# Softmax attention layer: three of four heads turned by DVE blocks and DRAM instead of two; drains, norms and copies placed anew on ACT and POOL

## The chip, the cores and the metric

The kernel runs on one core of a Trainium2 chip. Times are device microseconds (us) of one execution. The kernel before was run three times for its median; one further execution was profiled.

## The reference, cut to what matters

The whole program is a chain of four layers on x of 8 batches x 512 positions x 512 features in fp32: two linear-attention layers, one softmax-attention layer, and a state-space layer (a front part and a long scan). Only the softmax layer (the reference's L2) is changed. For each batch it computes, with 16 heads of 32 features:

```
xn = layer_norm(x) ;  q, k, v = xn @ Wq + bq, xn @ Wk + bk, (xn @ Wv + bv) * keep
p  = softmax(q k^T + mask)          per head, 512 x 512
y  = p v ;  h = silu(layer_norm(y) * gain + shift)
x  = x + h @ Wo + bo
```

## The kernel before, in words

The layers run one after the other, with a barrier of all engines between them. The changed function is `softmax_layer` (lines 1091 to 1739). It runs 8 batches of 16 steps, 128 steps in all. A step g of a batch treats four heads (a quad, `HG = 4`) for 128 rows of queries: quad `g // 4`, row tile `g % 4`.

**One step, four heads.** PE makes the scores of four heads into four PSUM banks (`scores`, L1445), 32 rows of the array each. DVE adds the mask, takes the row's maximum and writes to SBUF (`maxima`, L1631, heads 0 and 1; `maxima_b`, L1642, heads 2 and 3). ACT takes the exponential and the row's sum (`exps`, L1343; `exps_b`, L1350). Before the product with v, the 128 x 512 probabilities have to be turned. There are two ways:

- The first two heads (`HP = 2`): PE transposes four 128 x 128 blocks into the one bank `t_bank` (`turn`, L1461), and ACT copies it to `prob_t` (`turned`, L1357). There is one bank, so the second turn of a step waits for ACT's copy of the first.
- The last two heads: DVE transposes blocks of 32 x 32 (`turn_b`, L1652) into `blocks_of(step)` (in the tile `xs`, in the last batch in `w[0]`; two halves in turn), SP stores them to DRAM (`move`, L1223, into one of three `p_d` buffers) and loads them back in another order into `prob_bt` (`move_back`, L1237, four DMAs a step; a ring of `PB_RING = 3`). These two heads run `LEAD = 3` steps ahead, so that the way through DRAM has time.

Then `values` (L1479) multiplies the turned probabilities of the step before with v, 16 matmuls, in the program of two instructions each, four heads side by side (128 rows x 32 columns of the array).

**Work around the heads.** Projections and transpositions of the neighbouring batches are dealt out to the steps as fillers (`slots`, lines 1104 to 1113), at most one in each of two places of a step: place 0 between the two turns, place 1 after the values. In batch b: K of b+1 in steps 0 to 3, Q of b+1 in steps 4 to 7, V of b+1 in 8 to 11, O (the output projection) of b-1 in 12 to 15, all in place 0, of eight instructions of 128 x 512; YT (y turned to rows) of b-1 in 1 to 4, TY (normed y turned back) of b-1 in 7 to 10, T (normed x turned) of b+2 in 12 to 15, in place 1. In the first batch there is no O, in the last one no K, Q, V and T. A filler's bank is one of two, so it waits until the filler two before it is drained. `ENGINE` (line 1099) says who drains: ACT T, K and Q; DVE YT, TY, V and O. One `silu` over all of h per batch runs on ACT after the last TY, in step 11.

**Orders written by hand.** Each engine runs its own list of instructions in order. PE, per step (lines 1497 to 1509): scores of heads 0 and 1 for step+1, scores of heads 2 and 3 for step+4, turn 0, filler of place 0, turn 1, values of step-1, filler of place 1. DVE (1681 to 1727): the two `maxima`, then `turn_b` and `maxima_b` alternating, drains of place 0, norms and statistics, `y_copy` (every fourth step: the finished quad's y out of its bank `v_bank`, L1659), drains of place 1. DVE also norms x (`normed`, L1541, steps 0 and 1), multiplies v by the mask `keep` (L1613), norms y (`y_normed`, L1591, step 6) and, in the last batch, does the norm and scale of the next layer's first batch (`front_...`). ACT (1370 to 1387): `exps` 0, `turned` 0, drains, `silu`, `turned` 1, `exps` 1, both `exps_b`, drains. POOL (1307 to 1316) makes the reciprocal roots of the norms and adds the output bias to the residual (L1297). SP (1241 to 1279) issues all DMAs in one queue: per step the store, then the loads of the step before, which wait for the store and for the values that free the ring's place (lines 1231 to 1235); besides, per batch, the store of x (step 1), the load of the next x (step 2), the load of the residual (step 3) and the mask's row.

Of the kernel before, what the change touches and what calls it, by code (L numbers as in the profile page):

```python
# [16 lines left out]
P = 128  # L17
B = 8
# [1072 lines left out]
def softmax_layer(nc, sems, d, mod_all, banks, x_in, x_out, ahead):  # L1091
# [6 lines left out]
    PT_RING, PB_RING, LEAD, HP = 2, 3, 3, HG // 2  # L1098
    ENGINE = {"YT": "dve", "T": "act", "K": "act", "TY": "dve", "Q": "act", "O": "dve", "V": "dve"}
# [4 lines left out]
    for b in range(B):  # L1104
        at = {}
        for k in range(4):
            for g, h, name, c in ((k, 0, "K", b + 1), (4 + k, 0, "Q", b + 1), (8 + k, 0, "V", b + 1), (12 + k, 0, "O", b - 1),
                                  (1 + k, 1, "YT", b - 1), (7 + k, 1, "TY", b - 1), (12 + k, 1, "T", b + 2)):
                if 0 <= c < B:
                    at[g, h] = (name, c, k)  # L1110
        for g, h in sorted(at):
            slots[b * GROUPS + g, h] = [at[g, h]]
            order.append(at[g, h])
# [18 lines left out]
    with ExitStack() as ctx:  # L1132
# [9 lines left out]
        mask_in = sb("mask_in", [P, T])  # L1142
# [6 lines left out]
        prob, prob_b = sb("prob", [P, 2 * HP, T]), sb("prob_b", [P, 2 * HP, T])  # L1149
        prob_t = sb("prob_t", [P, PT_RING, HP, TT * P])  # L1150
        prob_bt = sb("prob_bt", [P, PB_RING, 4, HP, P])
        y_t = sb("y_t", [P, DT, T])
        y, h_t = ahead["w_mod"][0][:, 0:TT, :], ahead["w_mod"][0][:, TT:ET, :]
        s_max, s_max_b = sb("s_max", [P, 2 * HP]), sb("s_max_b", [P, 2 * HP])
# [35 lines left out]
        with nc.Block() as block:  # L1190

            @block.sync
            def _(sp):
# [13 lines left out]
                def load_mask(b):  # L1207
                    sp.dma_start(mask_in[:, :], d["mask2"][b].broadcast_to([P, T])).then_inc(mask_loaded, 16)
# [9 lines left out]
                def move(step):  # L1218

                    sp.wait_ge(pb_turned, HP * (step + 1))  # L1220
# [7 lines left out]
                def move_back(step):  # L1228
# [7 lines left out]
                    for j in range(4):  # L1236
                        sp.dma_start(prob_bt[j * 32:(j + 1) * 32, step % PB_RING, :, :, :].rearrange("c i u n -> c i (u n)"),  # L1237
                                     moved[:, j * 256:(j + 1) * 256].rearrange("(i c) x -> c i x", i=4)
# [14 lines left out]
                for step in range(STEPS):  # L1253
# [5 lines left out]
                    if g == 0 and b + 1 < B:  # L1259
                        sp.wait_ge(mask_ready, b + 1)  # L1260
# [6 lines left out]
                    if g == 2 and b + 3 == B:  # L1267
# [14 lines left out]
            def _(pool):  # L1282
# [1482 lines left out]
```

## Time and profile before

| what | value |
|---|---|
| time of the three runs shown | 5375.7, 5373.41, 5370.2 us; median 5373.41 |
| the profiled execution's own time | 5372.22 us |
| its span | 5370.4 us |
| busy share of the span | PE 97%, DVE 79%, ACT 55%, POOL 54% |
| the softmax layer in it | about 1334 to 2313 us from the span's start |

The span goes from the first instruction to the last; a run's own time has a little around it. PE is the matmul engine and PEld its weight load, DVE the vector engine, ACT the scalar engine, POOL the GpSimd, SP the queue that issues DMAs. A busy engine has an instruction in flight. Matmuls overlap, and their modelled ends reach past the start of the next one; the distance from start to start is the time that one takes. A profile line such as "L1461 ... x1024 | 162.7, 282 | 36.1 <-ACT ..." names a line of the kernel, what it writes and reads, how often, the busy time, the mean of one in ns, and the idle time ahead of it with what ended it.

### The profile page before, as it was taken

How to read it: one execution, taken by the hardware profiler on the slowest of the kernel's cores; microseconds unless marked ns; L12 is line 12 of the kernel's file. 1: busy time of each engine (PE TensorE's matmuls, PEld its weight loads, DVE VectorE, ACT ScalarE, POOL GpSimd, SP SyncE). 2: the span in 40 equal slices, each digit the busy share in tenths (PEclk: the TensorE clock that was granted, in tenths of full speed). 3: DMA queues.
4: the chain of work that ended last, by engine and by line, in shares of the span. 5: the costliest groups of instructions: out<-in, count | busy, mean ns of one | idle time of the engine just before them, and what ended most of it. 6: DMA issues, size and time to landing. Idle time of an engine off the chain costs nothing.

```text
span 5370.4 us, 134609 instructions
## 1 busy us (share of the span) xinstructions
PE 5188.2 (97%) x56814; PEld 3089.2 (58%) x56814; DVE 4238.0 (79%) x6022; ACT 2928.1 (55%) x4944; POOL 2897.5 (54%) x948
## 2 busy tenths in 40 slices
PE   8899989998999999789999999999999999999999
PEld 3555545554455555444455666666666666666665
DVE  1466646664577777745499999999999999999997
ACT  0122222222466666612477777777777677776774
POOL 0011101110000000034499999999999999999997
PEclk9999999999999999989999999999999999999999
DMA  7222222222455554556411112111121111211111
GB/s 248 96 73 67 65 77 59 68 67 79 156 167 183 192 179 168 169 175 209 146 53 34 53 63 71 59 40 55 65 71 51 47 55 65 69 43 50 63 61 37
DMA packets 328126, 503.46 MB, mean 94 GB/s; under 512 B 47577, under 2 KB 189786, under 8 KB 317290
## 3 DMA queue, kind: packets, MB, share of 16 engines
q1 hardware_dynamic: 324642, 489.73, 27.8%
q8 instruction: 436, 7.14, 0.5%
q10 hardware_dynamic: 2896, 5.34, 0.3%
q14 instruction: 152, 1.25, 0.1%
HBM read 314.16 MB, written 142.00 MB: 85 GB/s over the span
## 4 chain that ended last, share of the span: by engine, by line
POOL 23%; PE 22%; DVE 3%; issue 3%; ACT 0%; POOLq 0%; DVEq 0%; ACTq 0%
POOL sc_state L2282 20%; PE wide L2450 8%; PE wide L2466 7%; PE wide L2423 5%; DVE sc_state L2607 3%; PE wide L2478 1%; POOL sc_diag L2249 1%; POOL sc_y_sum L2259 1%; PE wide L2430 1%; PE wide L2405 0%; POOL sc_resid L2269 0%; POOL sc_o_gated L2266 0%; PE wide L2486 0%; DVE sc_y_sum L2585 0%; ACT sc_decay L2384 0%
## 5 line engine op out<-in xcount | busy, mean ns | idle before, releaser
L2282 POOL TENSOR_TENSOR sc_state<-sc_state,sc_c_rows 128x2048 f32<-128x2048 f32 x512 | 2331.2, 4567 | 125.6 <-DVE sc_state L2607 124.4
L2607 DVE TENSOR_TENSOR_SCAN sc_state<-sc_decay,wide 128x512 f32<-128x512 f32 x2048 | 2336.2, 1200 | 31.3 <-PE wide L2450 24.2
L2450 PEld LDWEIGHTS wide<-sc_diag,sc_du_t 64*64 64x64 f32 x32768 | 1047.9, 133 | 525.9 <-issue 346.0
L2450 PE MATMUL wide<-sc_diag,sc_du_t 64*64 64x128 f32 x32768 | 1218.8, 272 | 18.4 <-DVE sc_state L2607 17.9
L2466 PE MATMUL wide<-sc_state,half 64*64 64x512 f32 x8192 | 1198.1, 591 | 2.5 <-POOL sc_state L2282 2.1
L2384 ACT ACTIVATE sc_decay<-sc_delta,neg_a 128x512 f32<-128x512 f32 x1024 | 723.6, 718 | 452.4 <-DVE sc_state L2607 447.4
L2384 ACT ACTIVATE sc_decay<-sc_delta_x,neg_a 128x512 f32<-128x512 f32 x1024 | 710.1, 717 | 286.8 <-DVE sc_state L2607 282.6
L2466 PEld LDWEIGHTS wide<-sc_state,half 64*64 64x64 f32 x8192 | 405.7, 133 | 162.9 <-issue 128.3
L2423 PE MATMUL wide<-set 128*128 128x512 f32 x1024 | 476.1, 608 | 0.0
L751 POOL TENSOR_SCALAR l_rstd<-l_mv 128x4 f32<-128x4 f32 x16 | 3.8, 234 | 564.6 <-DVE l_mv L948 564.6
L2423 PEld LDWEIGHTS wide<-set 128*128 128x128 f32 x1024 | 185.1, 191 | 208.7 <-issue 208.7
L1291 POOL TENSOR_SCALAR l_rstd<-l_mv 128x4 f32<-128x4 f32 x9 | 2.3, 257 | 488.2 <-DVE l_mv L1535 485.1
L1631 DVE CUSTOM_DVE_ANT_0 l_prob<-wide,l_mask_add 128x512 f32<-128x512 f32 x256 | 166.6, 688 | 101.6 <-PE wide L1445 101.6
L1461 PEld LDWEIGHTS wide<-ident,l_prob 128*128 128x128 f32 x1024 | 116.5, 142 | 198.5 <-issue 124.9
L542 PE MATMUL wide<-ahead_w,l_h_t 128*128 128x512 f32 x512 | 227.2, 602 | 1.7 <-ACT l_h_t L788 1.7
L533 PE MATMUL wide<-l_xn_t,ahead_x_wk 128*128 128x512 f32 x512 | 224.3, 596 | 1.9 <-issue 1.9
L542 PE MATMUL wide<-ahead_w,l_xn_t 128*128 128x512 f32 x512 | 222.5, 592 | 1.0 <-PEq L84 1.0
L542 PE MATMUL wide<-ahead_xn_wq,l_xn_t 128*128 128x512 f32 x512 | 222.5, 592 | 0.6 <-PEq L84 0.6
L1996 PE MATMUL wide<-fr_xn_t,fr_wx 128*128 128x512 f32 x512 | 222.8, 593 | 0.0
L1303 POOL TENSOR_SCALAR l_y_rstd<-l_y_mv 128x4 f32<-128x4 f32 x8 | 1.9, 234 | 404.4 <-DVE l_y_mv L1586 404.4
L1357 ACT ACTIVATE l_prob_t<-wide 128x512 f32<-128x512 f32 x256 | 149.6, 584 | 126.4 <-PE wide L1461 126.4
L1343 ACT ACTIVATE l_prob<-l_prob,l_s_max 128x512 f32<-128x512 f32 x256 | 184.1, 719 | 53.3 <-DVE l_s_max L1631 52.0
(258 smaller groups left out, 7490.7 us busy)
## 6 DMA issues: line engine op xcount, KB each, us to landing
l_prob_bt<-p_d SPq DMA_DIRECT2D x512, 128.0 KB
sc_c_rows<-c_d SPq DMA_DIRECT2D x64, 1024.0 KB, 4.7
p_d<-ahead_xs SPq DMA_DIRECT2D x112, 512.0 KB, 2.6
set<-wz_tiles SPq DMA_DIRECT2D x128, 256.0 KB, 2.7
x<-ahead_out SPq DMA_DIRECT2D x24, 1024.0 KB, 5.0
l_k_tm<-l_k_blocks SPq DMA_DIRECT2D x256, 64.0 KB, 2.0
ahead_x_wk<-x SPq DMA_DIRECT2D x16, 1024.0 KB, 7.4
sc_mx<-mx_d SPq DMA_DIRECT2D x64, 256.0 KB, 2.8
```

The costliest lines, as they stand in the source:

```text
L533: last = pe.matmul(bank_of(name, m)[:, :], weight[:, k, m * P:(m + 1) * P], xn_t[:, k, :], start=(k == 0), stop=(k == DT - 1))
L542: last = pe.matmul(bank_of(name, t)[:, :], src_t[:, k, t * P:(t + 1) * P], weight[:, k, :], start=(k == 0), stop=(k == DT - 1))
L1343: act.activation(prob[:, at, :], prob[:, at, :], ACT.Exp, scale=-1.0, bias=s_max[:, at:at + 1], accum_out=q_sum[b % 2][:, g % TT, h:h + 1] ...
L1357: act.activation(prob_t[:, step % PT_RING, i, :], t_bank, ACT.Copy).then_inc(pt_ready, 1)
L1631: dve.tensor_tensor_reduce(out=prob[:, at, :], in0=s_banks[i], in1=mask_add[b % 2][:, :], op0=ALU.add, op1=ALU.min, scale=-1.0, scalar=3.0e38,
L1996: last = pe.matmul(banks[6 + m % 2], wx[:, k, m * P:(m + 1) * P], xn_t[j][:, k, :], start=(k == 0), stop=(k == DT - 1))
L2282: pool.tensor_tensor(state[quad % STATES][:, :, :], state[quad % STATES][:, :, :], c_rows[(r * 4 + q) % ROWS][:, :, :], ALU.mult).then_inc ...
L2384: act.activation(decay[step % DECAYS][:, :], of[:, :], ACT.Exp, scale=neg_a[:, s, m, n:n + 1]).then_inc(decay_ready, 1)
L2423: last = pe.matmul(z_bank, w_z[slot % WZ][:, k, :], xn_t[:, k, :], start=(k == 0), stop=(k == DT - 1))
L2450: last = pe.matmul(to[cols_to, k, :, :], du_t[slot % 2][rows, k, of * 64:(of + 1) * 64], diag[r % 2][rows, c, k, :, :], start=True, stop=True)
L2466: ins = pe.matmul(acc[i][to * 64:(to + 1) * 64, :], half[g * 64:(g + 1) * 64, :], state[quad % STATES][g * 64:(g + 1) * 64, n, :], start=( ...
L2607: dve.tensor_tensor_scan(state[quad % STATES][:, step % 4, order], decay[step % DECAYS][:, order], pair[:, i, order], 0.0, ALU.mult, ALU.a ...
```

## The change

It does the following in `softmax_layer`, and widens `p_d` to 1536 columns:

- Of the four heads only the first is turned by PE and copied by ACT; three (`HB = 3`) go through DVE and DRAM. PE has one `turn` per step, DVE three `turn_b`. Stores have 768 KB, loads 4 x 192 KB.
- `PB_RING` goes from 3 to 2, so a load waits for the values one step later than before. The second half of the blocks has a tile of its own, `blocks_1`.
- TY is drained by ACT instead of DVE, and `y_copy` moves from DVE to ACT, between the second and third `exps_b`. TY sits in steps 8, 9 and 10 (its last two tiles both in step 10, one of them behind V in place 0).
- x's norm (`normed`) and the mask of v (`kept`) run on POOL.
- y's norm is split over steps 6 and 7; statistics of x move to steps 8 to 11, its load from step 2 to step 4.
- The mask is loaded straight into `mask_add` in step 1 and scaled in place in step 10; `mask_in` is gone.

The diff, cut to its core:

```diff
-    PT_RING, PB_RING, LEAD, HP = 2, 3, 3, HG // 2
-    ENGINE = {"YT": "dve", "T": "act", "K": "act", "TY": "dve", "Q": "act", "O": "dve", "V": "dve"}
+    PT_RING, PB_RING, LEAD, HB = 2, 2, 3, HG - 1
+    ENGINE = {"YT": "dve", "T": "act", "K": "act", "TY": "act", "Q": "act", "O": "dve", "V": "dve"}
...
-                                  (1 + k, 1, "YT", b - 1), (7 + k, 1, "TY", b - 1), (12 + k, 1, "T", b + 2)):
+                                  (1 + k, 1, "YT", b - 1), (min(8 + k, 10), k != 2, "TY", b - 1), (12 + k, 1, "T", b + 2)):
...
         def blocks_of(step):
 
-            home = xs if step < (B - 1) * GROUPS else w[0]
-            half = home[:, step % 2 * 2:step % 2 * 2 + 2, :].rearrange("p a n -> p (a n)")
-            return half.rearrange("p (j u n) -> p j u n", j=4, u=HP)
+            if step % 2:
+                home = blocks_1[:, :]
+            else:
+                home = (xs if step < (B - 1) * GROUPS else w[0])[:, 0:HB, :].rearrange("p a n -> p (a n)")
+            return home.rearrange("p (j u n) -> p j u n", j=4, u=HB)
...
                 def move(step):
 
-                    sp.wait_ge(pb_turned, HP * (step + 1))
+                    sp.wait_ge(pb_turned, HB * (step + 1))
...
-                    if g == 0 and b + 1 < B:
-                        sp.wait_ge(mask_ready, b + 1)
+                    if g == 1 and b + 1 < B:
+                        if b >= 1:
+                            sp.wait_ge(s_drained, b * GROUPS)
+                            sp.wait_ge(sb_drained, b * GROUPS * HB)
                         load_mask(b + 1)
...
-                    if g == 2 and b + 3 < B:
+                    if g == 4 and b + 3 < B:
                         sp.wait_ge(xn_ready, (b + 3) * TT)
                         load(b + 3)
...
+                def normed(b):
+                    pool.wait_ge(rstd_ready, b + 1)
+                    pool.wait_ge(f_full, full("T", b - 1, DT - 1))
+                    for t in range(TT):
+                        pool.tensor_scalar(xn[:, t, :], x[:, t, :], mv[:, t, 0:1], rstd[:, t:t + 1],
+                                           ALU.subtract, ALU.mult).then_inc(xn_ready, 1)
+
+                def kept(b):
+                    for k in range(TT):
+                        wait_drained(pool, "V", b, k)
+                        pool.tensor_scalar(v_tm[b % 2][:, k, :], v_tm[b % 2][:, k, :],
+                                           keep[:, b * TT + k:b * TT + k + 1], None, ALU.mult).then_inc(v_ready, 1)
+
                 norms(1)
+                normed(1)
+                kept(0)
                 norms(2)
                 for b in range(B):
+                    if b + 2 < B:
+                        normed(b + 2)
                     if b >= 1:
                         y_norms(b - 1)
                     biased(b)
+                    if b + 1 < B:
+                        kept(b + 1)
                     if b + 3 <= B:
                         norms(b + 3)
...
                 for step in range(STEPS):
                     if step + 1 < STEPS:
-                        exps(step + 1, 0)
-                    turned(step, 0)
+                        exps(step + 1)
+                    turned(step)
+                    if step + 1 + LEAD < STEPS:
+                        exps_b(step + 1 + LEAD, 0)
                     for part in slots.get((step, 0), []):
                         drain(*part)
                     if (step, 0) in silu_at:
                         silu(silu_at[step, 0])
-                    turned(step, 1)
-                    if step + 1 < STEPS:
-                        exps(step + 1, 1)
                     if step + 1 + LEAD < STEPS:
-                        exps_b(step + 1 + LEAD, 0)
                         exps_b(step + 1 + LEAD, 1)
+                    if step % TT == 0 and step >= TT:
+                        y_copy(step // TT - 1)
+                    if step + 1 + LEAD < STEPS:
+                        exps_b(step + 1 + LEAD, 2)
                     for part in slots.get((step, 1), []):
                         drain(*part)
...
+                y_copy(B * DT - 1)
                 for k in range(4):
+                    drain("TY", B - 1, k)
                     wait_drained(act, "TY", B - 1, k)
                     act.activation(h_t[:, k, :], h_t[:, k, :], ACT.Silu).then_inc(silu_ready, 1)
...
-                    turn(step, 0)
+                    turn(step)
                     for part in slots.get((step, 0), []):
                         filler(*part)
-                    turn(step, 1)
                     if step >= 1:
                         values(step - 1)
...
                     if step + 1 < STEPS:
-                        maxima(step + 1, 0)
-                        maxima(step + 1, 1)
-                    if step + LEAD < STEPS:
-                        turn_b(step + LEAD, 0)
-                    if ahead_of:
-                        maxima_b(step + 1 + LEAD, 0)
-                    if step + LEAD < STEPS:
-                        turn_b(step + LEAD, 1)
-                    if ahead_of:
-                        maxima_b(step + 1 + LEAD, 1)
+                        maxima(step + 1)
+                    for i in range(HB):
+                        if step + LEAD < STEPS:
+                            turn_b(step + LEAD, i)
+                        if ahead_of:
+                            maxima_b(step + 1 + LEAD, i)
                     for part in slots.get((step, 0), []):
                         drain(*part)
-                    if g in (0, 1) and b + 2 < B:
-                        normed(b + 2, (2 * g, 2 * g + 1))
-                    if g >= 12 and b + 3 <= B:
-                        norm_stats(b + 3, (g - 12,))
-                    if g == 15 and b + 3 <= B:
+                    if 8 <= g < 12 and b + 3 <= B:
+                        norm_stats(b + 3, (g - 8,))
+                    if g == 12 and b + 3 <= B:
                         norm_means(b + 3)
...
-                    if g == 6 and b >= 1:
-                        y_normed(b - 1)
-                    if g == 7 and b + 1 < B:
+                    if g in (6, 7) and b >= 1:
+                        y_normed(b - 1, (2 * g - 12, 2 * g - 11))
+                    if g == 10 and b + 1 < B:
                         mask(b + 1)
-                    if g % TT == 0 and step >= TT:
-                        y_copy(step // TT - 1)
```

## Rows read from the trace of the kernel before

**Rows 1.** Page, part 1: busy us, share of the span, instructions

```profile
PE 5188.2 (97%) x56814; PEld 3089.2 (58%) x56814; DVE 4238.0 (79%) x6022; ACT 2928.1 (55%) x4944; POOL 2897.5 (54%) x948
```

**Rows 2.** Windows: us, busy PE PEld DVE ACT POOL (x), PEclk, DMA share, GB/s

```profile
1478.35:1499.75 21.40, 14.98 (x206) 9.11 (x204) 17.24 (x44) 17.99 (x43) 0.00 (x0) 1.00 0.57 191
1732.40:1844.90 112.50, 112.14 (x946) 60.26 (x945) 86.25 (x210) 75.52 (x176) 7.05 (x5) 1.00 0.54 181
2172.90:2248.90 76.00, 48.36 (x613) 29.19 (x612) 67.53 (x167) 48.72 (x121) 7.44 (x5) 0.93 0.62 200
```

**Rows 3.** Windows of the value matmuls alone (line 1479)

```profile
1413.00:1478.35 65.35, 10.81 (x320) 8.13 (x320) 1.00 0.54 177
```

**Rows 4.** Waits, 1478 to 1500 us: who waited: us, times, longest

```profile
PE wide L1461 <- ACT l_prob_t L1357: 6.4, 4, 1.6
```

**Rows 5.** Timeline of PE, one step: start, us, line, count

```profile
1740.55 1.14 PE L1445 MATMUL wide<-l_k_t,l_q_t 32*128 32x512 f32 x8
1741.62 0.66 PE L1461 MATMUL wide<-ident,l_prob 128*128 128x128 f32 x4
1742.11 3.60 PE L1423 MATMUL wide<-l_xn_t,ahead_x_wk 128*128 128x512 f32 x8
1745.55 0.60 PE L1461 MATMUL wide<-ident,l_prob 128*128 128x128 f32 x4
1746.08 0.30 PE L1479 MATMUL wide<-l_prob_t,l_v_tm 128*32 128x128 f32 x2
```

**Rows 6.** Timeline of PE, a V projection followed by scores

```profile
1386.60 0.59 PE L1432 MATMUL wide<-ahead_w,l_xn_t 128*128 128x512 f32 x1
1387.12 0.70 PE L1445 MATMUL wide<-l_k_t,l_q_t 32*128 32x512 f32 x2
```

**Rows 7.** Timeline of PE, first projection of a batch

```profile
1727.42 0.66 PE L1461 MATMUL wide<-ident,l_prob 128*128 128x128 f32 x4
1728.37 0.67 PE L1423 MATMUL wide<-l_xn_t,ahead_x_wk 128*128 128x512 f32 x1 [0.29 <-ACT l_xn_t L1328]
```

**Rows 8.** Lines of DVE, one batch: busy us, mean ns, idle before

```profile
L1652 DVE STREAM_TRANSPOSE ahead_xs<-l_prob_b 128x512 f32<-128x512 f32 x32 | 22.6, 706 | 0.8 <-ACT l_prob_b L1350 0.8
...
L1631 DVE CUSTOM_DVE_ANT_0 l_prob<-wide,l_mask_add 128x512 f32<-128x512 f32 x32 | 20.8, 688 | 10.7 <-PE wide L1445 10.7
L1616 DVE TENSOR_SCALAR set<-wide,gain,shift 128x512 f32<-128x512 f32 x4 | 3.2, 808 | 3.6 <-PE wide L1416 3.6
...
L1659 DVE COPY l_y_t<-wide 128x512 f32<-128x512 f32 x4 | 2.7, 687 | 3.5 <-PE wide L1406 1.8 <-PE wide L1479 1.7
...
L1541 DVE TENSOR_SCALAR ahead_xn_wq<-ahead_x_wk,l_mv,l_rstd 128x512 f32<-128x512 f32 x5 | 2.5, 541 | 0.0
```

**Rows 9.** Lines of ACT, one batch

```profile
L1357 ACT ACTIVATE l_prob_t<-wide 128x512 f32<-128x512 f32 x32 | 18.7, 584 | 15.5 <-PE wide L1461 15.5
...
L1328 ACT ACTIVATE l_xn_t<-wide,l_cols 128x512 f32<-128x512 f32 x4 | 3.0, 762 | 0.0
```

**Rows 10.** Timeline of POOL and DVE around POOL's long addition

```profile
1769.33 4.56 POOL L1297 TENSOR_TENSOR ahead_out<-ahead_out,l_rows 128x2048 f32<-128x2048 f32 x1
...
1772.07 0.70 DVE L1652 STREAM_TRANSPOSE ahead_xs<-l_prob_b 128x512 f32<-128x512 f32 x1
1772.70 0.65 DVE L1642 CUSTOM_DVE_ANT_0 l_prob_b<-wide,l_mask_add 128x512 f32<-128x512 f32 x1
...
1773.29 2.25 DVE L1591 TENSOR_SCALAR set<-set,l_y_mv,l_y_rstd 128x512 f32<-128x512 f32 x4
```

**Rows 11.** Timeline of ACT and DVE, end of the layer

```profile
2276.55 1.28 ACT L1390 ACT_TABLE_LOAD   x1
...
2286.20 1.92 DVE L1591 TENSOR_SCALAR set<-set,l_y_mv,l_y_rstd 128x512 f32<-128x512 f32 x4 [1.47 <-POOL l_y_rstd L1305]
```

**Rows 12.** Timeline of SP, the four loads of a step

```profile
1747.28 1.74 SPq L1237 DMA_DIRECT2D l_prob_bt<-p_d  x4
```

**Rows 13.** Line 1223, the stores: us from issue to landing, 1500 to 2150

```profile
DMA to landing us min/median/max: 2.6/2.6/8.0
```

More of the change, by code:

```diff
@@ L1330, in drain @@
                         ins = act.activation(k_t[b % 2][:, k, :], f_bank(name, b, k), ACT.Identity, bias=col(BK, k))
+                    elif name == "TY":
+                        ins = act.activation(h_t[:, k, :], f_bank(name, b, k), ACT.Identity,
+                                             scale=mod_all["gain"][:, layer, k, b:b + 1],
+                                             bias=mod_all["shift"][:, layer, k, b:b + 1])
                     else:
@@ L1434, in filler, with scores @@
                     last.then_inc(f_full, 1)
-                def scores(step, i, banks_of, full_of, drained_of):
+                def scores(step, i, full_of, before):
                     b, g = step // GROUPS, step % GROUPS
                     quad, t = g // TT, g % TT
-                    if g == 0 and i % HP == 0:
+                    if g == 0 and i < 2:
                         wait_drained(pe, "K", b, DT - 1)
@@ L1442, in scores, with turn @@
                     if step > 0:
[L1443 removed]
+                        pe.wait_ge(*before)
                     head = slice(dh * i, dh * (i + 1))
[L1445 removed]
+                    pe.matmul(s_banks[i], q_t[b % 2][head, quad, t * P:(t + 1) * P], k_t[b % 2][head, quad, :],
                               start=True, stop=True).then_inc(full_of, 1)
                 def scores_a(step):
[L1449 to L1450 removed]
+                    scores(step, 0, s_full, (s_drained, step))
                 def scores_b(step):
[L1453 to L1459 removed]
+                    for i in range(HB):
+                        scores(step, 1 + i, sb_full, (sb_drained, (step - 1) * HB + i + 1))
+                def turn(step):
+                    pe.wait_ge(p_ready, step + 1)
+                    if step >= 1:
+                        pe.wait_ge(pt_ready, step)
                     for m in range(TT):
                         last = pe.transpose(t_bank[:, m * P:(m + 1) * P],
[L1462 removed]
+                                            prob[:, step % 2, m * P:(m + 1) * P], ident[:, :])
                     last.then_inc(pt_full, 1)
@@ L1535, in norm_means @@
                         dve.bn_aggr(mv[:, t, :], stats[:, t, :]).then_inc(mv_ready, 1)
-                def normed(b, ts):
-                    dve.wait_ge(rstd_ready, b + 1)
-                    dve.wait_ge(f_full, full("T", b - 1, DT - 1))
-                    for t in ts:
-                        dve.tensor_scalar(xn[:, t, :], x[:, t, :], mv[:, t, 0:1], rstd[:, t:t + 1],
-                                          ALU.subtract, ALU.mult).then_inc(xn_ready, 1)
                 def front_normed():
@@ L1663, in _ @@
                 norm_means(1)
-                normed(1, range(TT))
                 for step in range(LEAD):
-                    maxima_b(step, 0)
-                    maxima_b(step, 1)
+                    for i in range(HB):
+                        maxima_b(step, i)
                     if step >= 1:
-                        turn_b(step - 1, 0)
-                        turn_b(step - 1, 1)
+                        for i in range(HB):
+                            turn_b(step - 1, i)
                     for part in order[start - 8 + 2 * step:start - 6 + 2 * step] if step < 2 else ():
@@ L1674, in _ @@
                 norm_means(2)
-                maxima(0, 0)
-                maxima(0, 1)
-                turn_b(LEAD - 1, 0)
-                turn_b(LEAD - 1, 1)
-                maxima_b(LEAD, 0)
-                maxima_b(LEAD, 1)
+                maxima(0)
+                for i in range(HB):
+                    turn_b(LEAD - 1, i)
+                for i in range(HB):
+                    maxima_b(LEAD, i)
                 for step in range(STEPS):
@@ L1734, in _ @@
                 y_means(B - 1)
-                y_normed(B - 1)
-                for k in range(4):
-                    drain("TY", B - 1, k)
+                y_normed(B - 1, range(TT))
                 for k in range(4):
```

122 lines of the change are left out of this document (51 added, 71 removed).

## The prediction, made before the change was run

> **What bounds the kernel now.** The profiled execution took 5372.2 us, its span 5370.4; the median of the three runs shown is 5373.4, so the sum below is made against 5372.2 and stands 1.2 us under the median. I read the page first: PE is busy 97% of the span [rows 1], but that is a mean over layers, and the change touches one. So I asked for windows of the softmax layer [rows 2]. In a middle batch of 16 steps, 112.5 us, PE is busy 112.14 at full clock, with DVE at 86.25 and ACT at 75.52: what leaves PE there leaves the time, as long as DVE, next in line, is not reached. Two stretches differ: steps 12 to 15 of the first batch (21.4 us), and the first 12 steps of the last batch (76.0 us). They have no projection between the two turns, and PE is busy only 14.98 and 48.36 us. The waits say why: the second turn waits for ACT's copy of the first out of the single bank `t_bank` [rows 4].
>
> **One PE step**, row by row [rows 5]: scores at 1740.55, first turn 1741.62, projection 1742.11, second turn 1745.55, values 1746.08. From its start to the next group's, the second turn takes 0.53 us.
>
> **What the change removes from PE.** One of two turns per step, 0.53 at most; but is all of it won? Each of the eight projection matmuls ahead of the second turn takes 0.43 (3.44 / 8) to the next start; the same kind takes 0.52 (1386.60 to 1387.12) where scores, of another tile shape (32*128 against 128*128), follow directly [rows 6]. After the change the projection stands directly ahead of the values (128*32), so 0.09 comes back: I take 0.53 - 0.09 = **0.44 us per step**, and keep 0.53 as the other end. The Trainium skill, "TensorEngine Tiling (Array Packing)", Key Properties, says that changing the tiling mode drains the engine; by that rule the switch is paid by whichever 128*128 group comes last, and 0.53 would be too much; the 0.52 against 0.43 agrees.
>
> Term by term:
> - The ten full steps of the first batch (65.35 us, x320 value matmuls at 32 a step [rows 3]): 10 x 0.44 = 4.4.
> - Batches 1 to 6, six stretches like the one of 112.5 us: 16 x 0.44 = 7.0 each. Also, the first projection of a batch now starts 0.95 us after its turn (1727.42 to 1728.37 [rows 7]), where 0.49 is usual (1741.62 to 1742.11 [rows 5]), because ACT drains the last T late. ACT's queue ahead of that drain loses a copy and its wait for the second turn, so 0.46 goes. 7.5 x 6 = 45.0.
> - The 4 unfilled steps: the wait for the copy goes with the second turn. Late next is DVE: 17.24 busy [rows 2], plus 4 transposes at a pitch of 0.63 (1772.07 to 1772.70 [rows 10]), less the statistics moved to steps 8 to 11 and one `y_t` copy: about 17 of 21.4. Bounds 0 and 4.4; I take 3.5, near the DVE bound, as PE then waits for nothing within a step.
> - The last batch's first 12 steps: DVE was busy 67.53 of 76.0 [rows 2]. It gains 12 transposes (7.6) and loses three `y_t` copies and three TY drains (4.5): 70.6. At most 5.4 is won, at the other end nothing; 3 is taken, the middle. Its last 4 steps have projections: 4 x 0.44 = 1.7.
>
> **What it adds elsewhere.**
> - DVE, per batch: +16 transposes at 0.63 = 10.1; less 4 TY drains at 0.81, 4 `y_t` copies at 0.69, 4 norms and 4 mask multiplies at about 0.54, 10.3 together [rows 8]. It stays at 86 us, against a PE need of 105. In a step its seven score and transpose instructions take 4.4 us; they start 1.1 us into a PE step of 6.1, and end 0.6 us before the next.
> - ACT, per batch: -16 copies at 0.58 (9.3), +4 `y_t` copies at about 0.58, +4 TY drains at about 0.76, the price of the T drain, which has the same scale and bias out of PSUM [rows 9]. It gets 4 us lighter. A `y_t` copy now waits for the values at the end of the step, with `exps_b` of the third head queued behind it; DVE wants that one in the next step only, so this costs nothing. The last TY tile stays in step 10 and `silu` in step 11, but one or two drains (0.76 each) stand closer ahead of it, less a copy: the first O projection could be late by up to 0.9 a batch, 5 in all. Taken as 0, since `silu` has a step in hand.
> - POOL gets x's norm and v's mask, 8 instructions of 128x512. No such row exists: from below DVE's 0.54, from above a quarter of POOL's 4.56 for 2048 elements, 1.14 [rows 10]; I take 1.14, being the same engine: 9 us per batch on an engine busy 7.05 of 112.5 [rows 2]. Behind x's norm POOL has y's rstd queued, wanted in step 6, and the residual's addition; x itself is wanted 4 steps later by the x load (moved from step 2 to 4) and 12 later by T. Behind the mask, which waits for V's drains in steps 8 to 11, stands the next rstd, wanted in the next batch. Free, unless POOL is 4 steps late.
> - While POOL runs its 4.56 us addition, DVE's norm of y takes 2.25 for four [rows 10], against 1.92 alone [rows 11]. So POOL's new instructions can hold up DVE's `tensor_scalar`s, in steps 0, 6 and 10, by about 1 us; splitting y's norm over steps 6 and 7 takes as much off step 6. Neither is on PE's path: 0, the worse end in rival 5.
> - DMA: a store has 768 KB instead of 512, a load 192 instead of 128. Share 0.54 at 181 GB/s [rows 2], 20.4 MB per batch, become 28.8 MB and a share of at most 0.82 in 105 us. Not full.
> - SP's queue: the loads wait for the values one step later (ring of 2, not 3), and the next store stands behind them. After the values, four loads issue in 1.74 us, then the store [rows 12]. It lands in 2.6 (median now [rows 13]) to 3.9 us (half more bytes), so by 5.6 us; DVE overwrites that block 7.9 us after the values (a step of 6.1, scores 1.1, the first maximum 0.7). Slack 2.2 us. Landing has been up to 8.0 us [rows 13], behind a 1 MB transfer, three of which fall in a batch. I take 0.5 us per batch, 3 in all; the other end is rival 2.
> - The load of the mask and the x load wait for things done steps before; free.
> - Start: DVE has two instructions more ahead of step 0: 2 x 0.63, 1.2 (0 to 2.5). End: TY's drains and the `silu`s alternate on ACT, and the table load of 1.28 us [rows 11], today in an idle gap, falls behind the first drain: 2.5 (0 to 3.6).
>
> Sum: 4.4 + 45.0 + 3.5 + 3 + 1.7 - 3 - 1.2 - 2.5 = 50.9. 5372.2 - 50.9 = **5321 us**. Its own range is 5311 to 5333.
>
> **The rivals.**
> 1. *The turn's whole 0.53 is won.* 106 steps x 0.09 = 9.5 more: 5311, with the other terms at their better ends 5309 or less. Against it stands the 0.52 [rows 6].
> 2. *Stores late behind other transfers.* Four a batch (three of 1 MB and the mask) land after 8.0 us: 9.7 us after the values, 1.8 late, 0.6 of it covered by DVE's slack in a step: 1.2 x 4 x 6 = 29 lost instead of 3: 5347. For it the 8.0; against it the median of 2.6.
> 3. *DVE's waits stay; no change.* DVE idles 26.3 us per batch. If all of that stays, 86 + 26 = 112 and little is won but the unfilled steps: 5367. Against it: 10.7 of it is DVE waiting for the next step's scores [rows 8], which shrinks as PE gets faster.
> 4. *Slower: the late store in every step.* Place: the first transpose of a block, waiting for the store two blocks back. If loads and stores of half more bytes make every store land in 8 us, DVE is 1.2 late net per step against 0.44 won: 106 x 0.76 = 81 more, 5453. It decides from a landing of about 7.2 us on (6.2 allowed, 0.6 covered, 0.44 won). Against it: the median of 2.6 at two thirds of the bytes.
> 5. *POOL blocks DVE.* By rows: maxima and transposes beside POOL keep 0.65 and 0.70 [rows 10], so only the mask, the y norm and the reciprocal are exposed, 6 a batch at up to 1.14: 7 us of DVE per batch, with 18 free. None of it shows, or at worst half, 21 us: 5342. The Trainium skill, "SBUF — State Buffer", Who interferes with whom, says that DVE in a two-port mode and GpSimd exclude each other for a whole instruction; the 2.25 against 1.92 agrees.
>
> **Chances.** Forecast 0.70, rival 1 0.05, rivals 2 and 5 together 0.16, rival 3 0.05, rival 4 0.04. A measurement of this kernel can tell about 0.2%, 10.7 us, from no change: faster (under 5362.7) 0.91, the same 0.05, slower 0.04. The range goes from 5309, past rival 1, to 5349, past rivals 2 and 5.
>
> **What would show it.** Right: PE over 99% busy in a middle batch of 104 to 106 us, steps of 6.1 us (6.7 with a second transposition), no turn waiting for ACT's copy, DVE near 86 us a batch, the four unfilled steps near 18 us. Wrong: DVE transposes ended by a DMA (rivals 2 and 4); scores waiting for DVE's maxima throughout (rival 3); a last projection matmul of 0.43 ahead of the values (rival 1); POOL instructions far over 1.14, or the x load waiting for them; DVE's mask and y norm stretched (rival 5).

## The result and the profile after

The changed kernel takes 5380.7 us (median of 20 runs) against 5372.2 for the kernel before on the same chips: ratio 1.0016, 95% interval 1.001 to 1.0023. So it is slower by 0.1 to 0.2%, where 1% faster was forecast, and the time lies above the forecast's range. The profiled execution has a span of 5374.5 us, 4.1 above that of before.

Windows of the changed kernel, to set beside [rows 2]: ten full steps of the first batch, its four unfilled ones, a middle batch, another middle batch, the first 12 steps of the last; then four stretches of 2 us in and behind one stall (us, busy PE, PEld, DVE, ACT, POOL, granted clock, DMA share, GB/s).

```profile
1413.40:1484.60 71.20, 67.72 (x524) 31.94 (x523) 46.44 (x115) 40.79 (x98) 4.70 (x3) 0.95 0.79 233
1484.60:1504.95 20.35, 20.07 (x190) 10.41 (x189) 17.88 (x48) 15.45 (x38) 2.84 (x3) 0.92 0.96 292
1724.60:1834.35 109.75, 109.47 (x881) 54.03 (x881) 85.44 (x211) 73.98 (x168) 21.62 (x13) 1.00 0.86 262
1946.85:2062.90 116.05, 112.82 (x881) 55.28 (x880) 85.42 (x211) 74.16 (x168) 21.60 (x13) 0.97 0.81 246
2169.50:2244.80 75.30, 73.28 (x561) 36.51 (x560) 68.07 (x169) 45.20 (x110) 7.39 (x5) 0.75 0.92 282
...
1454.00:1456.00 2.00, 0.00 (x0) 0.00 (x0) 1.18 (x2) 0.00 (x0) 0.00 (x0) 1.00 0.63 223
...
1458.00:1460.00 2.00, 2.00 (x4) 0.49 (x2) 2.00 (x6) 1.66 (x6) 0.00 (x0) 0.50 1.08 297
1460.00:1462.00 2.00, 2.00 (x6) 1.25 (x6) 2.00 (x6) 0.35 (x3) 0.00 (x0) 0.50 0.56 224
...
1464.00:1466.00 2.00, 2.00 (x6) 0.76 (x4) 0.00 (x0) 0.00 (x0) 0.00 (x0) 1.00 0.00 0
```

The six middle batches, from the starts of the values, take 106.6 to 116.1 us, where 104 to 106 was expected: most are shorter than the 112.5 of before, one (116.05) is longer. The ten full steps of the first batch grew from 65.4 to 71.2. DVE's work is as forecast (85.4 a batch). What is new in these batches is time in which PE waits with nothing in flight (1454 to 1456) and, behind it, a granted clock of 0.50, the 1.2 GHz level, where the middle batch of before had a mean of 1.00 [rows 2].

The timeline of the changed kernel: first an undisturbed PE step, to set beside [rows 5], then a stall (start, us, engine, line, instruction, count, idle before it and what ended it).

```profile
1738.96 1.14 PE L1481 MATMUL wide<-l_k_t,l_q_t 32*128 32x512 f32 x8
1740.04 0.66 PE L1496 MATMUL wide<-ident,l_prob 128*128 128x128 f32 x4
1740.53 3.60 PE L1459 MATMUL wide<-l_xn_t,ahead_x_wk 128*128 128x512 f32 x8
1744.06 0.30 PE L1514 MATMUL wide<-l_prob_t,l_v_tm 128*32 128x128 f32 x1
1745.07 0.66 PE L1442 MATMUL wide<-ident,l_y_t 128*128 128x128 f32 x4
1745.66 1.14 PE L1481 MATMUL wide<-l_k_t,l_q_t 32*128 32x512 f32 x8
...
1989.31 2.66 SPq L1239 DMA_DIRECT2D l_prob_bt<-p_d  x4
1992.06 0.38 SPq L1274 DMA_DIRECT2D ahead_x_wk<-x  x1
1992.54 0.45 SPq L1225 DMA_DIRECT2D p_d<-ahead_xs  x1
...
1997.57 0.08 DVE L1651 DVE_READ_ACCUMULATOR2_ANT l_s_max<- 128x1 f32 x1
2005.17 0.71 DVE L1672 STREAM_TRANSPOSE ahead_xs<-l_prob_b 128x512 f32<-128x512 f32 x1 [7.52 <-DMA p_d<-ahead_xs]
...
2006.53 4.50 PE L1481 MATMUL wide<-l_k_t,l_q_t 32*128 32x512 f32 x6 [3.14 <-DVE l_s_max_b L1662]
```

The step is what was forecast. One turn, then the projection, then the values: 6.70 us from scores to scores with a second transposition in it, 6.10 without (before 7.13 and 6.54). The eight projection matmuls take 3.53 to the first value matmul, where they took 3.44 to the second turn: the 0.09 of the switch of tile shape, on the row.

The stall is new. SP issues a step's four loads, a 1 MB x load right behind them, and only then the store. The store's block is wanted again two steps later; it has landed at 2005.1, 12.5 us after its issue, DVE has idled 7.52, and PE's scores wait for DVE's maxima.

The stores (line 1225, 1500 to 2150 us), to set beside [rows 13]: min, median and max of one in ns, who waited (us, times), and issue to landing.

```profile
L1225 SPq DMA_DIRECT2D p_d<-l_blocks x47: 337/376/1587, 1503.1 to 2141.4; - x47
L1225 SPq DMA_DIRECT2D p_d<-ahead_xs x47: 337/376/1127, 1508.0 to 2148.1; - x47
...
  DVE l_blocks L1672: 26.8, 12
  DVE ahead_xs L1672: 20.4, 5
...
DMA to landing us min/median/max: 4.5/5.8/12.5
```

Waits in SP's queue of the changed kernel in the same stretch (us, times, longest).

```profile
SPq L1237 <- PE wide L1514: 394.2, 94, 8.7
SPq L1225 <- DVE ahead_xs L1672: 4.0, 8, 1.4
...
SPq L1224 <- DMA l_prob_bt<-p_d: 1.3, 2, 0.8
SPq L1225 <- DVE l_blocks L1672: 0.9, 3, 0.4
```

The same of the kernel before:

```profile
SPq L1223 <- DVE ahead_xs L1652: 231.4, 93, 3.2
SPq L1235 <- PE wide L1479: 181.7, 93, 2.5
```

SP now spends 394 us of 650 in the loads' wait for the values (before 182), and nearly none in the store's own wait for DVE (4.9, before 231): when the store gets its turn, its block has mostly been turned already. Its median landing is 5.8 us, where 2.6 to 3.9 was taken.

### The profile page after: what moved, and what is told of

The parts are those of the page before. It is cut to its first block, busy times and chain, and to the rows that moved or that the text cites. A ratio compares the mean times of both kernels' runs of the same rounds, so it can differ in the third digit from the quotient of the medians.

```text
span 5374.5 us, 133457 instructions
## 1 busy us (share of the span) xinstructions
PE 5212.1 (97%) x56302; PEld 3058.1 (57%) x56302; DVE 4235.5 (79%) x6026; ACT 2916.2 (54%) x4880; POOL 3006.2 (56%) x1008
## 4 chain that ended last, share of the span: by engine, by line
POOL 23%; PE 22%; DVE 3%; issue 3%; ACT 0%; POOLq 0%; DVEq 0%; ACTq 0%
POOL sc_state L2283 20%; PE wide L2451 8%; PE wide L2467 7%; PE wide L2424 5%; DVE sc_state L2608 3%; PE wide L2479 1%; POOL sc_diag L2250 1%; POOL sc_y_sum L2260 1%; PE wide L2431 1%; PE wide L2406 0%; POOL sc_resid L2270 0%; POOL sc_o_gated L2267 0%; PE wide L2487 0%; DVE sc_y_sum L2586 0%; ACT sc_decay L2385 0%
## 5 line engine op out<-in xcount | busy, mean ns | idle before, releaser
L1377 ACT ACTIVATE l_prob_b<-l_prob_b,l_s_max_b 128x512 f32<-128x512 f32 x384 | 275.2, 718 | 111.3 <-DVE l_s_max_b L1662 111.0
L1662 DVE CUSTOM_DVE_ANT_0 l_prob_b<-wide,l_mask_add 128x512 f32<-128x512 f32 x384 | 250.4, 654 | 22.7 <-PE wide L1481 22.7
L1481 PE MATMUL wide<-l_k_t,l_q_t 32*128 32x512 f32 x1024 | 221.5, 665 | 13.3 <-DVE l_s_max_b L1662 7.8
L1321 POOL TENSOR_SCALAR l_v_tm<-l_v_tm,l_keep 128x512 f32<-128x512 f32 x32 | 50.2, 1569 | 291.1 <-DVE l_v_tm L1637 291.1
L2479 PE MATMUL wide<-sc_w_out,sc_y_sum 128*128 128x256 f32 x896 | 212.0, 379 | 0.0
L830 ACT ACTIVATE l_v_tm<-l_v_tm,l_keep 128x512 f32<-128x512 f32 x64 | 45.1, 720 | 288.0 <-DVE l_v_tm L1026 288.0
```

The costliest lines, as they stand in the source:

```text
L1377: act.activation(prob_b[:, at, :], prob_b[:, at, :], ACT.Exp, scale=-1.0, bias=s_max_b[:, at:at + 1], accum_out=q_sum[b % 2][:, g % TT, h: ...
L1662: dve.tensor_tensor_reduce(out=prob_b[:, at, :], in0=s_banks[1 + i], in1=mask_add[b % 2][:, :], op0=ALU.add, op1=ALU.min, scale=-1.0, scal ...
L2479: last = pe.matmul(z_bank[:, 0:256], y_sum[b % 2][:, k, t * P:(t + 1) * P], w_out[:, k, h * 256:(h + 1) * 256], start=(k == ks[0]), stop=( ...
```

## Theories

**A**: the stores are late because of their place in SP's queue, right behind four loads that wait for the values. **B**: the bytes themselves, half more per step. **C**: DVE and POOL hinder each other, now that POOL has x's norm and v's mask. Each experiment is an edit of the changed kernel unless the text says otherwise, and is timed beside the kernel before. The slack, used from here on, is the time from a store's landing to DVE's next transposition into its block.

### 1. The stores ahead of the loads (store_first)

```
-                    if step >= 3:
-                        sp.wait_ge(pb_loaded[(step - 3) % 2], 64 * ((step - 3) // 2 + 1))
-                    sp.dma_start(d["p_d"][step % 3], ...
+                    if step >= 4:
+                        sp.wait_ge(pb_loaded[(step - 4) % 2], 64 * ((step - 4) // 2 + 1))
+                    sp.dma_start(d["p_d"][step % 4], ...
...
-                    if step >= 1:
-                        move_back(step - 1)
+                    if step >= 2:
+                        move_back(step - 2)
```

(`p_d` has four buffers, and the end of the loop two `move_back`s.) Each load still waits for the same values; only the store that stood behind it goes first. The fourth buffer by itself can give little: in the changed kernel SP waited 1.3 us in all for a free one (line 1224 above).

> The changed kernel with one thing moved: in SP's queue the loads lag the stores by two steps instead of one (p_d has four buffers), so a store no longer stands behind loads that wait for the values. Loads are issued at the same moment as in the changed kernel. Theory A (stores are late because of their place in SP's queue; DVE's first transpose of a block waits for them and PE's scores wait for DVE): landing of a store falls from a median near 5.7 us to under 4.5, DVE waits ended by a store's DMA fall from 49 us in the middle batches to under 10, time 5318 to 5335 us. Theory B (the bytes themselves are too much, whatever the order): landings stay over 5 us, time 5365 to 5385. Theory C (DVE or its sharing with POOL is the bound): landings fall, the time stays over 5355.

Measured: 5321.2 us, ratio 0.9907 [0.9891, 0.9924]. Windows of a middle batch, the unfilled steps and the last batch's first 12:

```profile
1473.50:1493.70 20.20, 18.56 (x189) 9.82 (x188) 15.68 (x44) 14.09 (x35) 2.85 (x3) 0.83 0.97 282
1704.80:1809.55 104.75, 104.65 (x881) 52.42 (x880) 86.17 (x211) 74.06 (x168) 21.61 (x13) 1.00 0.92 274
2123.05:2193.50 70.45, 65.25 (x561) 33.68 (x560) 67.79 (x169) 44.98 (x110) 7.40 (x5) 0.81 0.98 293
```

Its stores (line 1225), who waited, and landing:

```profile
  DVE ahead_xs L1672: 2.3, 2
...
DMA to landing us min/median/max: 3.3/4.1/11.0
```

Order alone makes up the whole loss: 59.5 us. The same 768 KB land in 4.1 us where no loads stand directly ahead, though the DMA engines are busier in the middle batch (a share of 0.92 against 0.86). A store is issued 3.5 us (median) after the last load; in the changed kernel it was 0.5. The trace also gives the slack (stores between 1500 and 2040 us): median 1.0 us in the changed kernel, under 0.3 in 18 of 78; 5.95 here, under 0.3 in 3 of 83. Stores behind 1 MB still take up to 11.0 us here, and it costs next to nothing: between 1500 and 2150 us DVE waited for a store twice, 2.3 us in all.

### 2. Fewer bytes, same order (fewer_bytes)

```
-                    sp.dma_start(d["p_d"][step % 3], blocks_of(step).rearrange("p j u n -> p (j u n)")
+                    sp.dma_start(d["p_d"][step % 3][:, 0:1024], blocks_1[:, 0:1024] if step % 2 else
+                                 (xs if step < (B - 1) * GROUPS else w[0])[:, 0:2, :].rearrange("p a n -> p (a n)")
...
-                        sp.dma_start(prob_bt[j * 32:(j + 1) * 32, step % PB_RING, :, :, :].rearrange("c i u n -> c i (u n)"),
-                                     moved[:, j * HB * P:(j + 1) * HB * P].rearrange("(i c) x -> c i x", i=4)
+                        sp.dma_start(prob_bt[j * 32:(j + 1) * 32, step % PB_RING, :, 0:2, :].rearrange("c i u n -> c i (u n)"),
+                                     moved[:, j * 256:(j + 1) * 256].rearrange("(i c) x -> c i x", i=4)
```

Two thirds of the blocks' bytes are moved, so that the third block head's probabilities do not reach the values; their place in `prob_bt` is set to zero once.

> The changed kernel, order of the queue as it is, but each store and each load leaves out a third of its bytes (the third of the three heads is not moved; its part of prob_bt is set to zero once, so that head's share of the result is left out). Bytes per step are those of the kernel before. Theory A: the store still stands behind the loads, so it still lands after 4 to 5 us, and after more behind a 1 MB transfer; part of the loss stays, 5335 to 5365 us. Theory B: all of the loss was bytes, so landings fall to about 2.6 and the time to 5318 to 5330. Theory C: 5365 to 5385.

Measured: 5350.0 us, ratio 0.9956 [0.9939, 0.9973]. The stores' row:

```profile
DMA to landing us min/median/max: 2.6/3.4/11.0
```

With the bytes of before in the changed order, half of the loss stays (28.8 us over experiment 1). The median landing, 3.4 us, lies under the 4 to 5 that A expected and over B's 2.6. So B has a part, but no more than a part, and A needs no more bytes to cost something.

### 3. Norm and mask back on DVE (pool_back)

```
-                    if b + 2 < B:
-                        normed(b + 2)
...
+                    if g in (0, 1) and b + 2 < B:
+                        normed(b + 2, (2 * g, 2 * g + 1))
```

(The first two lines were POOL's, the others are DVE's; the mask's multiplications follow V's drain there, as before.)

> The changed kernel with x's norm and v's mask back on DVE, where they were before. Theories A and B: POOL's instructions were off the path; DVE has 4 us more per batch but waits for stores anyway: 5370 to 5392 us. Theory C (POOL's instructions hold up DVE): at least half of the 50 us comes back, under 5355.

Measured: 5380.2 us, ratio 1.0012 [1.0002, 1.0021]: the changed kernel's time. C falls, at least as long as the stores set the pace; experiment 8 asks again with the stores on time.

### 4. The kernel before with a ring of two (ring2_before)

```
-    PT_RING, PB_RING, LEAD, HP = 2, 3, 3, HG // 2
+    PT_RING, PB_RING, LEAD, HP = 2, 2, 3, HG // 2
```

> The kernel before with its ring of loaded probabilities cut from 3 to 2 and nothing else. Theory A: SP's loads wait for the values one step later and the next store is issued behind them, so the landing of a store rises from a median of 2.6 us to 4 or more with the bytes unchanged; DVE has 26 us idle per batch, so the time rises little, 5372 to 5390 us. Theory B: landings stay at 2.6 to 3 us, 5370 to 5376.

Measured: 5384.9 us, ratio 1.0024 [1.0014, 1.0033]. Waits of this kernel, SP's and DVE's:

```profile
SPq L1235 <- PE wide L1479: 416.1, 92, 7.9
...
DVE ahead_xs L1652 <- DMA p_d<-ahead_xs: 17.3, 9, 3.7
```

Its stores:

```profile
DMA to landing us min/median/max: 3.2/3.6/10.6
```

The ring alone, with nothing else of the change, brings the waits and costs 12 us: the landing goes from 2.6 [rows 13] to 3.6, over what B expected and under the 4 of A, and the slack by the trace from 9.1 to 4.0 us. In the changed kernel it is 1.0; the other 3.0 go with the rest of the change.

### 5. The 1 MB transfers in four pieces each (spread)

```
-                    if g == 1 and b >= 2:
-                        store(b - 2)
-                    if g == 4 and b + 3 < B:
...
+                    if g < 4 and b >= 2:
+                        store_piece(b - 2, g)
+                    if 4 <= g < 8 and b + 3 < B:
+                        load(b + 3, (g - 4,))
```

(The residual's four pieces come in steps 8 to 11, in the last batch in steps 4 to 7.)

> The changed kernel with its order in SP's queue kept, but each 1 MB transfer of a batch (x load, residual, x store) cut into four of 256 KB, one a step over 12 of the 16 steps. If a store is late enough to cost only where a 1 MB transfer stands ahead of it, the long steps of the middle batches (7.4 to 15 us) go and the time falls to 5325 to 5340 us. If the place behind the four loads is enough by itself, the stores stay late in many steps and it stays at 5365 us or over. If the sum of bytes in a step decides, the wait is spread over more steps and it comes to 5345 to 5365 us.

Measured: 5389.9 us, ratio 1.0033 [1.0022, 1.0044]. By the numbers that would have been the place alone. But the waits show a cost of the edit's own:

```profile
DVE l_stats L1576 <- DMA ahead_x_wk<-x: 6.8, 1, 6.8
```

This is one batch (1676 to 1708 us). Between 1500 and 2150 us there are five such waits, 32.4 us, and the first batch has one more of 7.1. DVE's row statistics start in step 8 and waited for all pieces, and SP issues the last one a step late. The run decides nothing; experiment 9 repeats it.

### 6. Both (first_and_spread)

Experiments 1 and 5 together.

> Both: the loads lag the store by two steps, as in the first experiment, and the 1 MB transfers are cut into 256 KB pieces. The first experiment left single late steps (7.06 in one batch, 8.65 where another begins) worth about 4 us in all. If those too were 1 MB transfers, 5314 to 5320 us; if they have another cause, the same as the first experiment within 4 us. If smaller pieces in more steps disturb stores that were on time, 5325 us or over.

Measured: 5324.0 us, ratio 0.9913 [0.9896, 0.9929], the same as experiment 1: batches 2 to 5 of 104.6 to 104.8 us in place of 104.6 to 106.1, paid for by a last batch of 102.1 in place of 96.4 (intervals between the starts of the values in the trace). With the store in its place little is left in the 1 MB transfers: 2.8 us over batches 1 to 6.

### 7. The kernel before with the stores first (lag_before)

The edit of experiment 1 on the kernel before, with its ring of three.

> The kernel before with only the queue's order of the first experiment: the loads of a step follow two stores later, four buffers in DRAM. If the order matters only because the changed kernel's two buffers make the loads wait for values, nothing changes here, where three buffers are kept: 5365 to 5380 us. If the order is a gain by itself, 5360 us or less.

Measured: 5372.1 us, ratio 1.0001 [0.9991, 1.0011]; all batches as before to 0.1 us. The order gains nothing by itself; it repairs what the shorter ring broke.

### 8. Stores first, norm and mask on DVE (first_pool_back)

Experiments 1 and 3 together.

> The first experiment with x's norm and v's mask back on DVE (8 operations of some 0.53 us a batch). If DVE has that much time to spare in a step of 6.1 to 6.7 us, the time stays at 5319 to 5328 us, and moving them to POOL was not needed for the gain. If DVE's chain is what the stores wait for, the steps that carry them grow by their time and it is 5335 us or more.

Measured: 5318.4 us, ratio 0.9902 [0.9886, 0.9919], the lowest of all, though within experiment 1's interval. In the profiles, too, it is 3.8 us under experiment 1, but the layer starts 4.2 us earlier there (1329.6 against 1333.8), in code that is the same; so the runs do not show it as a gain of the edit. Window of a middle batch:

```profile
1695.00:1799.60 104.60, 104.60 (x883) 52.42 (x882) 89.75 (x219) 73.98 (x167) 7.07 (x5) 1.00 0.92 275
```

DVE at 89.75 is still 15 us from PE. C falls with the stores on time as well, and that move to POOL was not needed.

### 9. The pieces again, each waited for alone (pieces)

```
-                    dve.wait_ge(x_loaded, (b + 1) * 64)
-                    for t in ts:
+                    for t in ts:
+                        dve.wait_ge(x_piece[t], (b + 1) * 16)
```

The edit is made in the kernel of experiment 5.

> The cut transfers again, with one more wait set right: in the fifth experiment DVE's row statistics waited for all four pieces of x and so for one that SP issues a step too late (6.8 us in each of five batches); here each waits for its own piece. Taking those 35 us from that run leaves about 5355 us. If 1 MB transfers ahead of the store were all of the loss, 5325 to 5340 us; if the place behind the four loads is enough alone, 5365 us or over; between them, both have a part.

Measured: 5342.0 us, ratio 0.9941 [0.9924, 0.9957]: in the case "between", but only 2 us over the case "1 MB alone". Window of a middle batch:

```profile
1711.50:1816.95 105.45, 105.45 (x884) 52.69 (x883) 86.08 (x211) 74.42 (x168) 21.56 (x14) 1.00 0.92 273
```

Its stores (line 1234):

```profile
  DVE ahead_xs L1686: 15.2, 14
  DVE l_blocks L1686: 12.8, 23
  DVE ahead_xn_wq L1686: 1.7, 1
...
DMA to landing us min/median/max: 4.6/6.0/8.8
```

With no 1 MB transfer ahead of a store, 38.7 of the 59.5 us are gone. The median landing is no better (6.0), the median slack is 0.1 us, and DVE waits more often (38 times in place of 17, 1.8 us at most), but DVE's free time covers most of that: batches 1 to 6 are each 0.3 to 1.5 us longer than in experiment 1. So the place takes the slack, and the 1 MB transfers are what then costs. The two profiles differ by 26 us, of which 15 lie in the first batch and the last: 84.2 against 81.3, 108.4 against 96.4. Of these, 8.8 are one step of the last batch (13.45 against 4.65), and the edit itself makes it: the residual's pieces land later, POOL's addition of 4.5 us waits for them and starts at 2199.4, POOL's reciprocal root stands behind it, and DVE waits 6.3 us for that (until 2205.3). Less these 8.8 us the run would be at some 5333 us, in the case "1 MB alone".

### 10. Everything back on DVE (first_all_back)

Experiment 8, and also TY's drains and `y_copy` back on DVE.

> The first experiment with everything that the change moved off DVE back on it: x's norm, v's mask, y's drains (TY) and y's copies. Left of the change: the third head through blocks and DRAM, and the stores ahead of the loads. DVE was busy 442 us of the 540 between 1500 and 2040 us there, and with these some 490. If a busy share of 0.9 still hides all of it, 5318 to 5326 us, and the heads alone are the gain; if the steps that carry several of these operations make PE wait, 5335 to 5365 us.

Measured: 5326.0 us, ratio 0.9911 [0.9895, 0.9928]. Window of a middle batch:

```profile
1710.00:1815.45 105.45, 105.28 (x881) 52.70 (x880) 94.69 (x227) 69.26 (x160) 7.07 (x5) 1.00 0.91 273
```

DVE at 94.69 of 105.45 still hides nearly all of it; in batches 2 to 5 two steps each grow, to 6.9 and 6.8, the only price there. Of the 7.6 us over experiment 8, batches 1 to 6 show 4.0; in the two profiles the layer also starts 8.3 us later, in code that is the same. So the third head is the gain, and the moves off DVE are worth little of it: some 4 us for y's drains and copies, nothing that these runs show for x's norm and v's mask.

## Why the prediction was wrong, step by step

All stages in us, from the starts of the values in the traces: forecast, and the difference to before measured in the changed kernel and in experiment 1.

| stage | forecast | changed kernel | stores first |
|---|---|---|---|
| up to the first values | +1.2 | +0.4 | -0.6 |
| ten full steps of the first batch | -4.4 | +5.8 | -4.4 |
| its four unfilled steps | -3.5 | -1.0 | -1.2 |
| batches 1 to 6 | -45.0 | -8.6 | -43.8 |
| last batch, first 12 steps | -3.0 | -0.6 | -5.5 |
| last batch, last 4 | -1.7 | +1.9 | -1.1 |
| end of the layer | +2.5 | +3.2 | +2.6 |
| the layers behind | 0 | +3.0 | +1.9 |
| stores, in all batches | +3.0 | (in the rows above) | (in the rows above) |
| sum | -50.9 | +4.1 | -52.1 |

**The step that failed** is the one on SP's queue: "It lands in 2.6 (median now [rows 13]) to 3.9 us (half more bytes), so by 5.6 us", "Slack 2.2 us" and "I take 0.5 us per batch, 3 in all". It had the mechanism (the ring of two, the store behind four loads, the 1 MB transfers) and mis-sized it. 2.6 was the landing of a store that was issued 3.4 us (median) after the last load; in the changed kernel that is 0.5. Half more bytes make 4.1 of it (experiment 1), about the upper end; the place adds 1.7 more: 5.8. The limit it was held against was nearly right: 5.8 and a slack of 1.0 allow 6.8, where 6.2 was worked out. A slack of 1.0 does not cover a 1 MB transfer, behind which a store takes up to 12.5 us, not 8.0. The DMA engines' share, too, was out of its bound: 0.86 (0.92 in experiment 1), where at most 0.82 was worked out.

The loss against experiment 1 is 59.5 us, not 3. The two profiles differ by 56.0: 10.2 in the first batch's ten full steps, 35.2 in batches 1 to 6, 7.8 in the last batch, and the rest in small terms. So **rival 2** (four late stores a batch, 5347) was what happened, with some three long steps in a middle batch, and too small in two ways. It has stalls in batches 1 to 6 only, and it prices one as the late time less 0.6, 29 us in these batches. Measured, a DVE wait of 7.42 us that ended at 1454.8 made a PE step of 15.63 in place of 6.10: 9.5 more, with the clock at 0.50 for some 7 us of it.

By the Trainium skill, "DMA: Bandwidth & Descriptors", Queues, rings and completion order, a transfer is split over up to 16 engines, and each of them takes a queue's descriptors in order. The trace agrees: the x load issued at 1992.06 landed 11.3 us later, at 2003.3, and the store behind it at 2005.1.

**PE's terms were right.** 6.10 and 6.69 us a step, the 0.09 of the switch, -4.4 and -43.8 (forecast 45.0, less the 3 for stores) once the stores are on time. By the Trainium skill, "TensorEngine Tiling (Array Packing)", Key Properties, a change of tiling mode drains the engine; the trace agrees, with 0.09 us for it here, and rival 1 (0.53) did not happen.

**Some luck** is in the sum: experiment 1 comes to the 5321 of the forecast, but the unfilled steps gave 2.3 us less than their term and the last batch's first 12 steps 2.5 more. The 1.2 for two more DVE instructions ahead of step 0 did not show: from the layer's start to the first values it takes 79.0 us before and 78.7 in both kernels; the rest of the table's first row arises ahead of the layer.

**The unfilled steps** were mis-sized: 1.2 in place of 3.5 even in experiment 1. In one of them PE, busy 0.55 us of the 2 from 1486 on, waited for ACT's copy and the loaded blocks until 1487.7; the clock fell to 0.50 until about 1493.7, and groups of value matmuls started 0.22 us apart (1488.12 to 1488.34) in place of 0.11. The forecast let everything run at full clock and gave the way through DRAM no price here. In experiment 2, with a third less to move, the four steps took 17.0 us at a granted clock of 1.00: 4.4 less than before. **The last batch** gained 5.5, the upper end (5.4), not the middle taken; its clock was 0.81 where before it had been 0.93.

**DVE and ACT** were right: 85.4 to 86.2 us of DVE, and 2.6 to 3.2 us (forecast 2.5) for the `silu`s behind TY's drains, which vanish with those drains and y's copies on DVE (experiment 10: 37.05 us from the last values to the end of the layer, before 37.14). **POOL** was out of its bounds: 0.54 to 1.14 us per instruction were given, 2.07 and 1.57 measured (lines of POOL, 1500 to 2150 us):

```profile
L1315 POOL TENSOR_SCALAR ahead_xn_wq<-ahead_x_wk,l_mv,l_rstd 128x512 f32<-128x512 f32 x20 | 41.3, 2075 | 88.1 <-PE wide L1447 88.1
L1321 POOL TENSOR_SCALAR l_v_tm<-l_v_tm,l_keep 128x512 f32<-128x512 f32 x24 | 37.7, 1570 | 194.8 <-DVE l_v_tm L1637 194.8
```

It did no harm, since POOL is busy 21.6 us of a batch; experiments 3 and 8 show it, and with it rival 5 falls. Rival 3 (DVE's waits stay) falls by experiment 1, whose middle batch takes 104.75. Rival 4 (late in every step) did not happen either: most steps kept their 6.10 or 6.69.

**Open**: the layers behind, whose code is the same, are 1.3 to 3.4 us longer in the profiles of all kernels with the third head. The third head is not needed for it: ring2_before has 2.2 too; lag_before, with its ring of three, has none. The clock's records show part of it: behind the layer the granted clock was 0.50 for 41.0 us in the changed kernel, in experiment 1 and in ring2_before, and for 34.1 before and in lag_before. What puts it there, no run shows. The changed kernel with a ring of three was not run, and moving the 1 MB transfers to another engine's queue was not tried. The Trainium skill, "DMA: Bandwidth & Descriptors", Issuing engines are not separate DMA queues, says that starting transfers from several engines saves only the time of issuing them; no run here shows it.

## What to carry to other kernels

A landing time in a profile belongs to a place in a queue: when a change makes the transfer ahead of it wait for something later, work out anew what is issued in front of it, and hold that against the slack of whoever waits for the buffer. In a queue that runs in order, issue first what is ready and is waited for (a store that frees a buffer), and after it what must itself wait (loads into a shortened ring). And when a forecast fails while every step of the bottleneck engine has the length expected, look for the few steps that don't: here some three in sixteen ate most of the gain of the middle batches.

## What the runs showed of the hardware that was not expected

A stall of PE costs more than its length. At 1452.8 PE ran dry; its next matmul started 3.4 us later, and from about 1457 to 1464 the granted clock was 0.50 (1.2 GHz), back at 1.00 at 1464; the step took 9.5 us longer than its neighbours. The same followed the stall that ends at 2006.53 (0.50 from about 2007 to 2013). From the first values to the last, the granted clock was 0.50 for 10 us before, 34 in experiment 1 and 68 in the changed kernel. Over the last batch's first 12 steps the mean clock was 0.93 before and 0.75 after, though PE shows more busy time (73.28 us of 75.30 in place of 48.36 of 76.0) for fewer matmuls (561 in place of 613): a high busy share there was no sign of more work done. POOL's `tensor_scalar` of 128x512 took 2.07 us with two operands per partition and 1.57 with one; DVE's took 0.54.
